# Third layer's 16x8-head attention: values as TensorE weights in four groups of output partitions, through a pipeline with hand-overs a tick apart

**Profiler page.** How to read it: one execution, slowest core, us unless ns; L and a number is a source line. 1 busy time by engine, 2 the same in 40 slices (tenths; PEclk the granted TensorE clock), 3 DMA queues, 4 the chain that set the end, 5 groups by cost and what they waited for, 6 DMA issues and landing times. The chain is left out here.

```text
span 2569.9 us, 51198 instructions
## 1 busy us (share of the span) xinstructions
PE 2303.3 (90%) x14795; PEld 1897.6 (74%) x14795; DVE 1382.3 (54%) x4646; ACT 1321.9 (51%) x3932; POOL 755.0 (29%) x857
## 2 busy tenths in 40 slices
PE   5785699999999699999979999958997999995899
PEld 5453488888888599999957777747884666664788
DVE  3687844444444344444434444457774666655665
ACT  0562166666666244444436666623444777772344
POOL 4685422222222000000024444420115455452000
PEclk9999999999999699999979999968997999996899
DMA  6331100000000000000000000000000000000000
GB/s 235 87 90 40 46 2 1 0 0 0 0 0 0 1 1 1 2 0 1 0 4 7 6 5 6 5 1 1 0 0 7 6 6 5 6 4 1 8 12 13
DMA packets 42901, 39.20 MB, mean 15 GB/s; under 512 B 6448, under 2 KB 36544, under 8 KB 42304
## 3 DMA queue, kind: packets, MB, share of 16 engines
q1 hardware_dynamic: 42816, 38.19, 4.8%
HBM read 36.01 MB, written 2.16 MB: 15 GB/s over the span
## 5 line engine op out<-in xcount | busy, mean ns | idle before, releaser
L1124 ACT ACTIVATE a_prob<-bank,a_neg_max 128x128 f32<-128x128 f32 x1024 | 293.2, 382 | 23.7 <-DVE a_neg_max L861 23.5
L861 DVE TENSOR_REDUCE a_neg_max<-bank 128x4 f32<-128x512 f32 x256 | 176.3, 689 | 230.1 <-PE bank L1002 140.7
L1034 PE MATMUL bank<-a_vals,a_probT 128*128 128x144 f32 x2048 | 296.0, 288 | 0.0
L1479 ACT ACTIVATE mlp_h<-bank,f_b 128x512 f32<-128x512 f32 x256 | 176.0, 688 | 231.6 <-PE bank L1450 231.6
L1450 PEld LDWEIGHTS bank<-f_w,mlp_h 128*128 128x128 f32 x2048 | 268.5, 191 | 22.4
L1450 PE MATMUL bank<-f_w,mlp_h 128*128 128x128 f32 x2048 | 270.1, 275 | 0.0
L1034 PEld LDWEIGHTS bank<-a_vals,a_probT 128*128 128x128 f32 x2048 | 268.2, 192 | 0.0
L1199 POOL TENSOR_TENSOR a_prob<-a_prob,a_rden 128x512 f32<-128x512 f32 x128 | 133.7, 1044 | 329.3 <-DVE a_rden L1245 329.3
L1133 ACT ACTIVATE a_probT<-bank 128x512 f32<-128x512 f32 x256 | 154.9, 605 | 143.8 <-PE bank L1016 143.8
L172 POOL TENSOR_TENSOR mlp_ln_rstd<-mlp_ln_var,minus_half 128x1 f32<-128x1 f32 x64 | 37.4, 584 | 624.4 <-DVE mlp_ln_var L167 624.4
L1371 ACT ACTIVATE a_prob<-bank,a_neg_max 128x128 f32<-128x128 f32 x512 | 182.0, 377 | 72.0 <-DVE a_rden L1245 43.2
(11 more groups left out here) (323 smaller groups left out, 5179.3 us busy)
## 6 DMA issues: line engine op xcount, KB each, us to landing
m_mb<-running_max_rows SPq DMA_DIRECT2D x32, 256.0 KB, 3.3
f_w<-in_f_w SPq DMA_DIRECT2D x2, 2048.0 KB
f_w<-in_experts SPq DMA_DIRECT2D x64, 64.0 KB, 1.8
a_ct<-in_ctxT SPq DMA_DIRECT2D x64, 64.0 KB, 1.9
X<-in_x SPq DMA_DIRECT2D x4, 512.0 KB, 5.3
ctxT<-in_ctxT SPq DMA_DIRECT2D x1, 2048.0 KB, 10.3
m_ct<-in_ctxT SPq DMA_DIRECT2D x32, 64.0 KB, 1.9
m_cn<-in_ctx SPq DMA_DIRECT2D x32, 64.0 KB, 1.9
```

Of the source, the lines that this page charges most:

```text
L861: V.tensor_reduce(neg_max[:, b, :], sc, AX.X, ALU.max, negate=True).then_inc(s["maxed"], 1)
L1034: mm = T.matmul(out, probT[:, b, i * P:(i + 1) * P], vals[:, d, own_at:own_at + WIDE_ROW], start=wide or h == 0, stop=wide or h == NH - 1)
L1124: ins = nc.scalar.activation(prob[:, b, i * P:(i + 1) * P], R.bank[2 + b][:, i * P:(i + 1) * P], ACT.Exp, bias=neg_max[:, b, i:i + 1])
L1479: nc.scalar.activation(h[:, g % 2, :], R.bank[g % 2][:, :], ACT.Gelu, bias=W["b1"][:, g:g + 1]) \
```

**Old kernel.**

| | before |
|---|---|
| time, median of 3 runs (lowest to highest) | 2567.12 us (2564.72 to 2567.85) |
| time of the profiled execution | 2571.66 us |
| span of its profile | 2569.9 us |
| TensorE multiplies / loads of weights, busy | 2303.3 us (90%) / 1897.6 us (74%) |
| VectorE, ScalarE, GpSimd busy | 1382.3, 1321.9, 755.0 us |
| mean granted clock of TensorE | 0.955 of full speed |

**Reference program.**

```python
Q = jnp.einsum('bxd,hde->bhxe', x, Wq) + bq[None, :, None, :]   # x: layer-normed, (32, 128, 128)
K = jnp.einsum('byd,hde->bhye', y, Wk) + bk[None, :, None, :]   # y: context, (32, 128, 128)
V = jnp.einsum('byd,hde->bhye', y, Wv) + bv[None, :, None, :]
scores = jnp.einsum('bhxe,bhye->bhxy', Q, K) * scale            # 16 heads, 128 x 128 each
attn = jax.nn.softmax(scores, axis=-1)
ctx = jnp.einsum('bhxy,bhye->bhxe', attn, V)                    # 8 features of each head
ctx = jnp.transpose(ctx, (0, 2, 1, 3)).reshape(B, Lx, H * hs)
x = x + ctx @ Wo + bo
```

**Patch.** The third layer's attention moves to a new function, `phase_narrow`; the fourth layer's stays in `phase_attention`. In the value product the roles are swapped: the weights are 32 columns, the values of one head padded with zeros to the 32 output partitions of its quad (head i of a quad at 8 i), and the transposed probabilities of the head are the 128 streamed columns. Each quad writes its own 32 partitions of one bank, so that the result comes out already transposed. A second set of products with ones in place of the values gives the denominators, spread over the same partitions. That is 32 products for a batch, issued in three parts (12, 12 and 8) in three successive ticks, with the quad as the inner loop. The transposition of the heads and its copy are gone; VectorE divides 128 x 128 elements. Every second copy of transposed probabilities is on VectorE. The buffers of probabilities hold a whole batch, and each hand-over has a tick of its own, so that the steps' lags grow (the last from 14 to 18 ticks). The keys come from the context that is resident in SBUF.

```diff
--- before.py
+++ after.py
+def phase_narrow(nc, R, A, kind):
+
+    NH, HD, NQ, HQ = 16, 8, 4, 4
+    scale = 8 ** -0.5 if kind == 2 else float(8) ** 0.5
+    S = {2: 7, 3: 11}[kind]
+    PV = S + 4
+    Y = S + 8
+    V_AT = {2: (8, 1), 3: (15, 0)}[kind]
+    OWN = 40
+    W = R.w[f"l{kind}"]
...
+        vals, ones_at = m.sb("vals", 2, NH * OWN), m.sb("ones_at", HQ * OWN)
+        den = m.sb("den", P)
+        neg_max = m.sb("neg_max", 2, HQ)
+        scaled_q = m.sb("scaled_q", 2)
+        prob, probT, headsT = m.sb("prob", NQ, HQ * P), m.sb("probT", 2, NQ, HQ * P), m.sb("headsT", 2, P)
...
+        def own(d):
+            return vals[:, d, :].rearrange("p (h e) -> p h e", e=OWN)[:, :, 0:HD]
...
+                run_ticks(sp, B, 1, [(load_k, 0), (load_v, 3)] if kind == 3 else [(load_v, 1)])
...
+                nc.gpsimd.memset(vals[:, :, :], 0.0).then_inc(s["zeros"], 1)
+                pool.wait_ge(s["zeros"], 1)
+                nc.gpsimd.memset(ones_at[:, :], 0.0).then_inc(s["ones"], 1)
+                pool.wait_ge(s["ones"], 1)
+                nc.gpsimd.memset(ones_at[:, :].rearrange("p (h e) -> p h e", e=OWN)[:, :, 0:HD], 1.0) \
+                    .then_inc(s["ones"], 1)
...
+                def row_max(u, d, g):
+                    k, b = quad(u, g), g % 2
+                    dve.wait_ge(s["scores"], k + 1)
+                    wait(dve, s["exped"], k - 1)
+                    sc = R.bank[2 + b][:, :].rearrange("p (h t) -> p h t", h=HQ)
+                    V.tensor_reduce(neg_max[:, b, :], sc, AX.X, ALU.max, negate=True).then_inc(s["maxed"], 1)
+
+                def copy_prob(u, d, g):
+                    dve.wait_ge(s["ptr"], quad(u, g) + 1)
+                    wait(dve, s["pv"], u - 1)
+                    V.tensor_copy(probT[:, d, g, :], R.bank[5][:, :]).then_inc(s["ptc_odd"], 1)
+
+                def normalise_heads(u, d, g):
+                    dve.wait_ge(s["pv"], u + 1)
+                    wait(dve, s["y"], u - 1)
+                    link = Chain(dve, s["o_link"], 1, u)
+                    link(V.reciprocal(den[:, :], R.bank[6][:, P:2 * P]))
+                    V.tensor_tensor(headsT[:, d, :], R.bank[6][:, 0:P], den[:, :], ALU.mult).then_inc(s["o"], 1)
...
+                    (row_max, S), (copy_prob, S + 3, 1), (copy_prob, S + 3, 3), (normalise_heads, PV + 3, 3)] + front +
+                    [(evac_v, V_AT[0] + 1, V_AT[1]), (residual, Y + 1, 3),
+                     (lambda u, d, g: norm.normalise(dve, u, d), Y + 2, 3)])
...
+                def project_q_k(u, d, g):
+                    wait(pe, s["qe"], u)
+                    T.matmul(R.bank[0][:, 0:P], W["q"][:, :], row(R.XNT, u), start=True, stop=True)
+                    T.matmul(R.bank[0][:, P:2 * P], W["kv"][:, 0:P], row(R.ctxT, u), start=True, stop=True) \
+                        .then_inc(s["q"], 1)
...
+                def turn_prob(u, d, g):
+                    k, b = quad(u, g), g % 2
+                    pe.wait_ge(s["exped"], k + 1)
+                    wait(pe, s["ptc_odd" if b else "ptc"], 2 * u + g // 2)
+                    for i in range(HQ):
+                        mm = T.transpose(R.bank[4 + b][:, i * P:(i + 1) * P], prob[:, g, i * P:(i + 1) * P],
+                                         R.ident[:, :])
+                    mm.then_inc(s["ptr"], 1)
+
+                def values(part):
+
+                    def fn(u, d, g):
+                        if part == 0:
+                            pe.wait_ge(s["ptc"], 2 * (u + 1))
+                            pe.wait_ge(s["ptc_odd"], 2 * (u + 1))
+                            pe.wait_ge(s["ve"], u + 1)
+                            wait(pe, s["o"], u)
+                        for what, i in ((0, 0), (0, 1), (0, 2), (0, 3), (1, 0), (1, 1), (1, 2), (1, 3))[
+                                3 * part:3 * part + 3]:
+                            for q in range(NQ):
+                                at = 32 * i if what else (q * HQ * OWN + 32 * i)
+                                stationary = ones_at[:, at:at + 32] if what else vals[:, d, at:at + 32]
+                                mm = T.matmul(R.bank[6][32 * q:32 * q + 32, what * P:(what + 1) * P], stationary,
+                                              probT[:, d, q, i * P:(i + 1) * P], start=i == 0, stop=i == HQ - 1)
+                        if part == 2:
+                            mm.then_inc(s["pv"], 1)
+                    return fn
+
+                def project_out(u, d, g):
+                    pe.wait_ge(s["o"], u + 1)
+                    wait(pe, norm.stored, u)
+                    T.matmul(R.bank[7][:, 0:D], headsT[:, d, :], W["o"][:, :], start=True, stop=True) \
+                        .then_inc(s["y"], 1)
...
+                front = [(project_q_k, 0, 0)] if kind == 2 else [(project_qk, 1, 0), (turn_qk, 7, 0)]
+                run_ticks(pe, B, NQ, [(lambda u, d, g: norm.transpose(pe, u, d), Y + 3, 3), (scores, S)] + front +
+                          [(project_v,) + V_AT, (turn_prob, S + 2), (project_out, Y, 3),
+                           (values(0), PV, 3), (values(1), PV + 1, 3), (values(2), PV + 2, 3)])
...
+                def exp(u, d, g):
+                    k, b = quad(u, g), g % 2
+                    act.wait_ge(s["maxed"], k + 1)
+                    wait(act, s["ptr"], k - 3)
+                    for i in range(HQ):
+                        ins = nc.scalar.activation(prob[:, g, i * P:(i + 1) * P],
+                                                   R.bank[2 + b][:, i * P:(i + 1) * P], ACT.Exp,
+                                                   bias=neg_max[:, b, i:i + 1])
+                    ins.then_inc(s["exped"], 1)
+
+                def copy_prob(u, d, g):
+                    act.wait_ge(s["ptr"], quad(u, g) + 1)
+                    wait(act, s["pv"], u - 1)
+                    nc.scalar.activation(probT[:, d, g, :], R.bank[4][:, :], ACT.Identity).then_inc(s["ptc"], 1)
...
+                run_ticks(act, B, NQ, [(lambda u, d, g: norm.store(act, u, d), Y + 3, 3)] + front + [(exp, S),
+                          (copy_prob, S + 3, 0), (copy_prob, S + 3, 2)])
...
@@ -1889,7 +2224,7 @@
 
 
 def l2_xattn(nc, R, A):
-    phase_attention(nc, R, A, 2)
+    phase_narrow(nc, R, A, 2)
 
 
 def l3_xattn(nc, R, A):
```

More of the change, by code:

```diff
@@ L1397, in phase_l1_xattn, with pair_count, quad, at_most @@
         m.clear_semaphores()
+def phase_narrow(nc, R, A, kind):
[7 more added lines that the diff above has]
+    W = R.w[f"l{kind}"]
+    with ExitStack() as ctx:
+        m = Memory(nc, ctx, f"a{kind}")
+        norm = NextNorm(nc, m, R, R.bank[7][:, 128:256])
+        cv = m.sb("cv", 2, P)
+        vals, ones_at = m.sb("vals", 2, NH * OWN), m.sb("ones_at", HQ * OWN)
[3 more added lines that the diff above has]
+        prob, probT, headsT = m.sb("prob", NQ, HQ * P), m.sb("probT", 2, NQ, HQ * P), m.sb("headsT", 2, P)
+        t_res = m.sb("t_res", 2, D)
+        names = ("zeros ones q v qe ke ve scores maxed exped ptr ptc ptc_odd pv o_link o y res_link bias "
+                 "half xs qkn qk_link qk_var qk_rstd qkT").split()
+        s = {n: m.sem(n) for n in names}
+        s_ck, s_cv = [m.sem("ck0"), m.sem("ck1")], [m.sem("cv0"), m.sem("cv1")]
+        if kind == 2:
+            q_k = m.sb("q_k", 2, 2, P)
+            q_half, k_half = ([m.sb(f"{n}_{h}", 2, P, dt=F32R) for h in ("high", "low")] for n in ("q", "k"))
+            k_masked = [m.sb(f"k_masked_{h}", 2, HQ, P, dt=F32R) for h in ("high", "low")]
+        if kind == 3:
+            qT, kT = m.sb("qT", 2, P), m.sb("k_masked", 2, HQ, P)
+            ck, xs = m.sb("ck", 2, P), m.sb("xs", 2, P)
+            cen, sq = m.sb("cen", 2, 2 * D), m.sb("sq", 2, 2 * D)
+            qk_sum, qk_var, qk_rstd = m.sb("qk_sum", 2, 32), m.sb("qk_var", 2, 32), m.sb("qk_rstd", 2, 32)
+            gb_head = m.sb("gb_head", 2, HQ)
+        def own(d):
+            return vals[:, d, :].rearrange("p (h e) -> p h e", e=OWN)[:, :, 0:HD]
+        def pair_count(u, d):
+            return (u // 2 + 1) * 16 if isinstance(u, int) else u * 8 + (16 - 8 * d)
+        def quad(u, g):
+            return u * NQ + g
+        def at_most(u, n, last):
+            return min(u + n, last) if isinstance(u, int) else u + n
+        with nc.Block() as block:
+            @block.sync
+            def _(sp):
+                def load_k(u, d, g):
+                    wait(sp, s["q"], u - 1)
+                    sp.dma_start(ck[:, d, :], row(A["ctxT"], u)).then_inc(s_ck[d], 16)
+                def load_v(u, d, g):
+                    wait(sp, s["v"], u - 1)
+                    sp.dma_start(cv[:, d, :], row(A["ctxT"], u)).then_inc(s_cv[d], 16)
+                run_ticks(sp, B, 1, [(load_k, 0), (load_v, 3)] if kind == 3 else [(load_v, 1)])
+            @block.gpsimd
+            def _(pool):
+                nc.gpsimd.memset(vals[:, :, :], 0.0).then_inc(s["zeros"], 1)
[4 more added lines that the diff above has]
+                    .then_inc(s["ones"], 1)
+                def qk_root(u, d, g):
```

(174 more changed lines are left out.)

**Estimate beforehand.** TensorE was taken to bound the third layer's attention; 0.64 us from values and 0.15 from the heads' transposition made 0.8 us a batch, 25 us over 32 batches, pipeline and clearing about cancelling: 2540 us, between 2485 and 2560.

**Outcome.** The kernel needs nearly the same time, 0.29% less.

| | before | after |
|---|---|---|
| median time, 20 runs each | 2567.41 us (2564.0 to 2573.25) | 2561.68 us (2547.01 to 2567.44) |
| ratio, 95% interval | | 0.9971 (0.9959 to 0.9983) |
| span of the profiled execution | 2569.9 us | 2552.0 us |
| TensorE multiplies, busy | 2303.3 us | 2276.0 us |
| VectorE / ScalarE, busy | 1382.3 / 1321.9 us | 1438.4 / 1283.0 us |

The change is a gain of 0.3%, 5.7 us. The profiled execution of the kernel after (2553.7 us) is one of its quicker ones, that of the kernel before (2571.66 us) one of its longer ones, so their spans differ by more, 17.9 us. The third layer's attention, from the last product of the feed-forward ahead of it to the first router product behind it, takes 375.8 us after (1305.7 to 1681.4) against 386.6 us before (1309.6 to 1696.2), 10.8 us less.

The account below looks back on a forecast made before the run.

Parts of the forecast that it names:

- the saving of one steady batch times 32: Third layer's attention: 0.8 us saved in each of 32 batches of 11.04 us, 25 us in all.
- the longer pipeline: End of the third layer's attention: the deeper pipeline adds about four light ticks, a few us.
- the smaller clearing of the values' buffers: Start of the third layer's attention: less to clear gives back about the few us that the deeper pipeline adds.
- The rate of four groups: New value product: two records of one product share a group, holding the rate near two groups'; at half, 90 us gain.
- 0.064 us a record: From the second layer's two-group product, 16 records in 1.02 us; applied to the new value product's 64 records per batch.
- 4.08: Cost in us of the new value product per batch, 64 records at 0.064 us, saving 0.64 us.
- the 4.72 us for the old values: Old value product: one quad holds TensorE 1.18 us, taken as 4.72 us of each batch.
- What TensorE no longer does comes off the end nearly one for one.: Third layer's attention: TensorE, busy all 40.00 us of a 40 us stretch, is the limit, so its savings shorten the kernel.
- still have room: ScalarE (27.06 of 40 us) gives half the probability copies to VectorE (18.08); both were said to keep spare time.
- The forecast of 0.8 us a batch: Third layer's attention, per batch: 0.64 us from the value product plus 0.15 us from the dropped transposition of the heads.

**Why the prediction was wrong: the gain is a quarter of the forecast.**

The forecast was 2540 us between 2485 and 2560, 1.1% faster; measured were 2561.68 us, 0.3% faster (ratio 0.9971, 0.9959 to 0.9983). The direction was right, the size was not.

**The main cause: the clock at the start of the phase.** The forecast took the saving of one steady batch times 32, counted the longer pipeline as a few light ticks, and let the smaller clearing of the values' buffers at the start give that back. It had no term for the clock. The clearing did give 2.9 us. But TensorE stayed at half clock for 48 us after the first scores instead of 13, and the second to fourth batch took 13.41, 16.29 and 13.64 us where a later one takes 10.15: 12.9 us lost there, of the 28 us that 0.89 us a batch is worth. The last four quads, again at half clock, lost another 5.0 us. Behind the last scores it took 4.4 us longer; with the clock up there, in a run with idle products, 1.2 us of that went, so about 3.3 us belong to the longer pipeline, near the few us that the prediction gave it. Idle products on TensorE ahead of and during the first quads, which compute nothing, took the median from 2561.68 to 2547.93 us (0.9921 of the kernel before, 0.9907 to 0.9935), although the clock in the traced execution was up only 36 us after the first scores. The same products took only 3.8 us off the kernel before, which had little to regain. With more of them the median was 2548.26 us, the clock was up 9 us after the first scores, and the second and third batch fell to 11.54 and 9.86 us with the same depth of pipeline. So the long batches come from the clock, and not from the depth.

**Why the clock rose later.** With the two loops of the value product exchanged, so that the products hold TensorE about twice as long, and nothing else changed, the clock was up 29 us after the first scores and not 48, in one execution of each. That fits a change which made shorter the very work that had brought the clock up, but it doesn't show it: with the shorter division below, and the value products as in the changed kernel, the clock rose only after 81 us. The prediction looked only at a stretch where the clock stood at 1.00.

**The rate of four groups.** A float32 product leaves two records in the profile. The prediction took 0.064 us a record from a product of the second layer that writes two groups of output partitions in turn, and argued that the two records of one product, which share a group, hold the rate there with four groups as well. That step failed: 24 records took 0.79 us, 0.033 each, so that the values cost about 2.1 us a batch and not 4.08. With the groups in succession instead of in turn the same 24 took 1.52 us. The Trainium skill, page "TensorEngine Tiling (Array Packing)", section "Tiling Modes", says that different tiles can load weights and multiply in parallel; the halved time agrees. Two readings behind the sum were also uneven. The 0.064 us has a gap of 0.17 us behind the 16 records in it, without which it is 0.053, while the 0.116 us for records without groups has none. And the 4.72 us for the old values take 1.18 us for each of four quads, where one of them held TensorE for 0.97 us; the four make 4.51 us.

**"What TensorE no longer does comes off the end nearly one for one."** This failed as well. TensorE's products, all kinds together, fell from 8.76 to 6.34 us a batch, 2.42 us, and the batch lost 0.89, because its gaps grew from 2.28 to 3.81 us. Of these 1.53 us about 0.5 are a new wait for the heads that VectorE divides; most of the rest are gaps between products of different shapes, for which the profile names no other engine. The wait for the heads comes from a cost that the prediction did not count: with the denominators spread over 128 columns, the reciprocal takes VectorE 0.95 us where it took 0.26 us. With the reciprocal taken of 16 columns only, VectorE saved 0.70 us a batch, the batch fell by 0.50 us to 9.65, and the kernel took 2550.74 us (0.9925 of before, 0.9909 to 0.9941). The prediction said that both engines "still have room", which is true of their busy time, 26.51 and 24.29 of 40 us after the change, and says nothing of when a result is ready. The Trainium skill, the same page, section "Performance Considerations", warns that after a faster product the copy of its results out of PSUM may become the bottleneck. The wait for the heads, which VectorE reads from there, agrees in part: it is 0.52 us of a batch of 10.15.

**Two errors that cancelled.** The forecast of 0.8 us a batch stands beside a measured 0.89. It was met by luck: the values became twice as cheap as assumed and the new gaps took the rest; it doesn't confirm the reasoning.

**What stays open.** The traced execution of the changed kernel took 2553.7 us, less than its median; its 20 times range over 20 us, with a mean granted clock of 0.952 in the fastest and 0.943 in the longest. That the longer ones keep the low clock for more batches is inferred: in the traced run with the shorter division the clock rose only 81 us after the first scores, with two batches of 16.70 us. No longer execution of the changed kernel itself was traced. What makes the clock fall at the end of the phase wasn't tried either.

**What to carry to other kernels.**

A change that makes TensorE's work shorter in a phase that begins at the low clock may leave the clock low for longer, as here for 48 us instead of 13: read the granted clock in windows over the start and the end of a phase, and the length of every batch, not only a steady stretch. Once the engine that was busy all the time has gaps, go through them by what ended each: an operation of another engine that it waits for is worth shortening, whatever that engine's busy share, and gaps between products of different shapes have to be counted as a cost of the new order. A sum that comes out right should be checked term by term, for two errors can cancel.

**What the runs showed of the hardware that was not expected.**

- The loads of 24 float32 records with 32 columns of weights and 128 streamed columns were spread over 1.32 us, 0.055 us each, with six in a row in one group of output partitions, and over 0.59 us, 0.025 us each, with four groups in turn; with 128 columns of weights 16 of them were spread over 1.86 us, 0.116 us each. What makes the narrow ones cheap in a row wasn't tried.
- The granted clock can rise and fall back before the work proper is under way: after the idle products it was at 1.00 from 1323 to 1330 us and then at 0.50 until 1364 us; in the ten us up to the fall TensorE had been busy for 7.84 us.
- At half clock a batch of the changed kernel took up to 16.29 us, 1.6 times the 10.15 us at full clock; with the shorter division it took 16.70 us, 1.7 times the 9.65 us at full clock.
